# Bytes for the exponentials of the first cross attention, turned as pairs of keys and unpacked by GpSimd

**Trace summary.** How to read it: one execution, slowest core, us unless ns; L and a number is a source line. 1 busy time by engine, 2 the same in 40 slices (tenths; PEclk the granted TensorE clock), 3 DMA queues, 4 the chain that set the end, 5 groups by cost and what they waited for, 6 DMA issues and landing times. The chain is left out here.

```text
span 1574.6 us, 23902 instructions
## 1 busy us (share of the span) xinstructions
PE 1397.5 (89%) x8036; PEld 981.6 (62%) x8036; DVE 1095.3 (70%) x2239; ACT 865.7 (55%) x2299; POOL 444.6 (28%) x515
## 2 busy tenths in 40 slices
PE   7876989866999689998679899999998989999969
PEld 5653444434776347876557678787877446666657
DVE  4687989834666566664568776765663779999953
ACT  2446989842123355425444545545454579999831
POOL 2244000000000000530346325533500047777710
PEclk9986999977999789998789999999999999999979
DMA  4001999975340322300200000000002344433120
GB/s 147 1 1 41 180 182 186 185 176 166 112 162 0 78 63 41 109 1 1 68 14 14 14 14 2 14 1 1 1 1 69 101 146 121 117 102 104 41 80 8
DMA packets 192390, 112.89 MB, mean 72 GB/s; under 512 B 150233, under 2 KB 166617, under 8 KB 191628
## 3 DMA queue, kind: packets, MB, share of 16 engines
q1 hardware_dynamic: 192268, 111.35, 27.6%
HBM read 77.51 MB, written 0.26 MB: 49 GB/s over the span
## 5 line engine op out<-in xcount | busy, mean ns | idle before, releaser
L671 DVE TENSOR_REDUCE x_row_max<-banks 128x1 f32<-128x512 f32 x248 | 152.6, 682 | 14.3 <-PE banks L365 13.9
L574 ACT ACTIVATE x_v_full<-banks,x_neg_max,x_q_scale 128x1024 int16<-128x1024 f32 x128 | 153.3, 1202 | 14.8 <-DMA x_v_full<-x_v_full 7.8
L211 PE MATMUL banks<-a_w_ring,x_normed_T 128*128 128x512 f32 x320 | 148.0, 603 | 4.8 <-DVE a_r L3189 4.8
L2670 DVE TENSOR_TENSOR ctx_tokens<-ctx_tokens,banks 128x512 f32<-128x512 f32 x128 | 87.8, 686 | 82.1 <-ACT x_weights_T L2556 60.2
L2388 PE MATMUL banks<-ctx_tokens,x_kT 128*128 128x512 f32 x272 | 140.1, 602 | 2.9 <-ACT ctx_tokens L2550 2.3
L2409 PEld LDWEIGHTS banks<-x_v,x_weights_T 128*128 128x128 f32 x896 | 113.0, 194 | 20.8 <-issue 17.6
L2409 PE MATMUL banks<-x_v,x_weights_T 128*128 128x129 f32 x896 | 118.1, 278 | 2.1 <-ACT x_weights_T L2566 2.1
L365 PE MATMUL banks<-x_kT_parts,x_qT_int 64*128 64x512 bf16 x512 | 105.2, 409 | 7.0 <-DVE x_row_max L671 3.3
L2504 POOL TENSOR_TENSOR ctx_tokens<-ctx_tokens 128x512 f32<-128x512 f32 (+1 forms) x48 | 65.8, 1372 | 141.7 <-DVE ctx_tokens L2650 141.7
L426 PEld LDWEIGHTS banks<-x_v_full,x_v_int 128*16 128x16 f16 x1024 | 57.5, 91 | 75.8 <-DMA x_v_full<-x_v_full 41.9
L211 PEld LDWEIGHTS banks<-a_w_ring,x_normed_T 128*128 128x128 f32 x320 | 59.6, 194 | 69.4 <-issue 69.4
(11 more groups left out here) (527 smaller groups left out, 3240.8 us busy)
## 6 DMA issues: line engine op xcount, KB each, us to landing
a_w_ring<-in_L_attn_WB_T SPq DMA_DIRECT2D x16, 512.0 KB
a_w_ring<-in_L_attn_WC_T SPq DMA_DIRECT2D x16, 512.0 KB
f_w_gate_up<-in_L_ffn_gate_up SPq DMA_DIRECT2D x18, 352.0 KB
ctx_tokens<-in_ctx SPq DMA_DIRECT2D x16, 256.0 KB, 5.8
x_wq<-in_L_xattn_Wq_T SPq DMA_DIRECT2D x8, 512.0 KB, 3.7
a_w_ring<-in_L_attn_Wth_T SPq DMA_DIRECT2D x8, 512.0 KB
a_bias_ring<-in_L_attn_B_bias_perm SPq DMA_DIRECT2D x16, 256.0 KB
a_bias_ring<-in_L_attn_C_bias_perm SPq DMA_DIRECT2D x16, 256.0 KB
```

The costliest lines, as they stand in the source:

```text
L211: last = nc.tensor.matmul(out, lhsT, rhs, start=(i == 0), stop=(i == len(pairs) - 1))
L574: nc.scalar.activation(eb[:, q % RING], k.ps[:, 2 + 2 * (q % 2):4 + 2 * (q % 2), :].rearrange("p a n -> p (a n)"), ACT.Exp, bias=nb[:, v % ...
L671: nc.vector.reduce_max(mx[:, u % 2, i:i + 1], k.bank(MBANK[m % 3]), AX.X).then_inc(s.max_taken, 1)
L2670: nc.vector.tensor_tensor(flat(top), flat(top), bank, ALU.max).then_inc(s.maxed, 1)
```

**Timings so far.**

| what | value |
|---|---|
| time, median of 3 runs | 1578.74 us (1578.72 to 1583.26) |
| profiled execution, time / span | 1576.28 us / 1574.6 us |
| busy share of the span: PE, PEld, DVE, ACT, POOL | 89%, 62%, 70%, 55%, 28% |
| 120 to 200 us: PE, DVE, ACT, POOL busy; DMA share | 65.39, 66.86, 65.65, 18.73 us; 0.60 |
| 200 to 280 us: PE, DVE, ACT, POOL busy; DMA share | 70.99, 72.27, 71.83, 0.00 us; 0.96 |
| 300 to 320 us: PE, DVE, ACT busy; DMA share | 17.72, 17.58, 17.32 us; 1.07 |

**Reference program.**

```python
def _fq_unsigned(x, axis):
    s = jnp.max(x, axis=axis, keepdims=True) / 255.0
    s = jnp.maximum(s, 1e-08)
    q = jnp.clip(jnp.round(x / s), 0.0, 255.0) * s
    return x + jax.lax.stop_gradient(q - x)
...
attn = _fq_unsigned(attn, axis=-1)
```

**Change tried.** The exponentials are written as unsigned bytes, and two neighbouring keys form one two-byte element of the DMA transpose. GpSimd then converts each turned chunk from bytes to f16 in an order that puts even and odd keys apart, and TensorE waits for that copy. The value tiles are projected from the even and the odd keys of each pair of tiles to match. The ring has 8 slots instead of 6; the lag stays 6. The factor 2^24 falls away. In the key phase VectorE takes the second half of the last three pairs' turned keys in ScalarE's place, the maxima 4 to 7 of the first unit are spread over the phase's last steps, the four value copies on GpSimd come one step later, and ScalarE waits for GpSimd's memset only at its first output copy. In the last FFN the scales of the first block of columns are loaded in the stage before, into a tile of their own.

```diff
@@ -264,30 +265,42 @@
         bh = vflat[0:3, 24 * D:27 * D].bitcast(BF16).rearrange("p (r n) -> p r n", r=3)
-        RING = 6
-        rows = vflat.bitcast(I16)
-        eb = rows[:, 0:RING * CK].rearrange("p (r n) -> p r n", r=RING)
-        pt = rows[:, RING * CK:2 * RING * CK].rearrange("p (r a n) -> p r a n", r=RING, n=P)
-        pt16 = vflat.bitcast(F16)[:, RING * CK:2 * RING * CK].rearrange("p (r a n) -> p r a n", r=RING, n=P)
+        RING, LAG = 8, 6
+        half = RING * CK // 2
+        eb = vflat.bitcast(U8)[:, 0:RING * CK].rearrange("p (r n) -> p r n", r=RING)
+        pairs = vflat.bitcast(I16)[:, 0:half].rearrange("p (r n) -> p r n", r=RING)
+        pt = vflat.bitcast(I16)[:, half:2 * half].rearrange("p (r a n) -> p r a n", r=RING, n=P)
+        pt8 = vflat.bitcast(U8)[:, RING * CK:2 * RING * CK].rearrange("p (r a n e) -> p r a e n", r=RING, n=P, e=2)
+        pf = vflat.bitcast(F16)[:, 2 * half:4 * half].rearrange("p (r a e n) -> p r a e n", r=RING, e=2, n=P)
 
                  "vdiag_ready vscale_in_psum vscale_ready v_int_ready v_ready max_scores max_taken bias_ready exp_scores exp_done pT_used "
                  "attn_ready oT_ready o_in_psum attnT_in_psum attnT_ready out_in_psum zeroed "
         MBANK = (0, 1, 7)
         NCH = NU * NQC
-        LAG = RING
         n_ln = k.n
 
+        ALONE = NP - 3
+
+        def kt_taken(engine, j, i):
+
+            if j < ALONE:
+                engine.wait_ge(s.kT_taken, 2 * j + i + 1)
+            elif i == 0:
+                engine.wait_ge(s.kT_taken, 2 * ALONE + j - ALONE + 1)
+            else:
+                engine.wait_ge(s.kT_half_taken, j - ALONE + 1)
+
         def part(j, c):
         with signals(nc, k.pool, names) as s, nc.Block() as block:
 
@@ -302,8 +315,8 @@
                     if q >= RING:
-                        sp.wait_ge(s.pT_used, q - RING + 1)
-                    sp.dma_start_transpose(pt[:, q % RING], eb[:, q % RING]).then_inc(pT_loaded[q % RING], 16)
+                        sp.wait_ge(s.unpacked, q - RING + 1)
+                    sp.dma_start_transpose(pt[:, q % RING], pairs[:, q % RING]).then_inc(pT_loaded[q % RING], 16)
 
@@ -329,7 +342,8 @@
                         for c in range(DC):
-                            last = nc.tensor.matmul(k.bank(bank, P, D, i * D), k.ctxt[:, c, a:a + P], wkv[:, c, half * D:(half + 1) * D],
+                            keys = k.ctxt[:, c, 2 * j * P + i:2 * (j + 1) * P:2] if half else k.ctxt[:, c, a:a + P]
+                            last = nc.tensor.matmul(k.bank(bank, P, D, i * D), keys, wkv[:, c, half * D:(half + 1) * D],
                                                     start=False, stop=(i == 1 and c == DC - 1))
@@ -337,7 +351,7 @@
                         if j >= 1:
-                            pe.wait_ge(s.kT_taken, 2 * (j - 1) + i + 1)
+                            kt_taken(pe, j - 1, i)
                         tgt = k.ps[:, 4 + i, :].bitcast(BF16)
@@ -366,7 +380,8 @@
                 def first_max(i):
-                    pe.wait_ge(s.kT_taken, 4 * (i + 1))
+                    for half in range(2):
+                        kt_taken(pe, 2 * i + 1, half)
                     if i >= 2:
@@ -404,8 +419,11 @@
                         first_max((j - 9) // 2)
-                for i in range(4, 8):
-                    first_max(i)
+                    if j == NP:
+                        first_max(4)
+                        first_max(5)
+                    if j > NP:
+                        first_max(5 + j - NP)
 
@@ -418,12 +436,12 @@
                     lane = 32 * (v % 4)
-                    pe.wait_ge(pT_loaded[q % RING], 16 * (q // RING + 1))
+                    pe.wait_ge(s.unpacked, q + 1)
                     if c == 0 and v >= 4:
                         tile = CB * c + i
-                        last = nc.tensor.matmul(k.ps[lane:lane + HD, 6, 0:P], vq[:, tile, h * HD:(h + 1) * HD], pt16[:, q % RING, i],
+                        last = nc.tensor.matmul(k.ps[lane:lane + HD, 6, 0:P], vq[:, tile, h * HD:(h + 1) * HD], pf[:, q % RING, i // 2, i % 2],
                                                 start=(tile == 0), stop=(tile == NKT - 1))
@@ -504,12 +522,18 @@
                         nc.gpsimd.tensor_tensor(part(m, 2), kr[:, m % 2], part(m, 1), ALU.subtract).then_inc(s.parts_ready, 1)
-                    if NP // 2 + 4 <= j < NP // 2 + 8:
-                        g = j - NP // 2 - 4
+                    if NP // 2 + 5 <= j < NP // 2 + 9:
+                        g = j - NP // 2 - 5
                         pool.wait_ge(s.v_int_ready, g + 1)
                         nc.gpsimd.tensor_copy(vq[:, VG * g:VG * (g + 1)], vi[:, g]).then_inc(s.v_ready, 1)
-                pool.wait_ge(s.kT_taken, NKT)
+                kt_taken(pool, NP - 1, 0)
+                kt_taken(pool, NP - 1, 1)
                 nc.gpsimd.memset(ot[:], 0.0).then_inc(s.zeroed, 1)
+                for q in range(NCH):
+                    pool.wait_ge(pT_loaded[q % RING], 16 * (q // RING + 1))
+                    if q >= RING:
+                        pool.wait_ge(s.pT_used, q - RING + 1)
+                    nc.gpsimd.tensor_copy(pf[:, q % RING], pt8[:, q % RING]).then_inc(s.unpacked, 1)
 
@@ -520,7 +544,7 @@
                 def take_keys(j):
-                    for i in range(2):
+                    for i in range(1 if j >= ALONE else 2):
                         act.wait_ge(s.kT_in_psum, 2 * j + i + 1)
@@ -555,6 +579,8 @@
                     act.wait_ge(s.pT_used, NQC * (v + 1))
+                    if v == 0:
+                        act.wait_ge(s.zeroed, 2)
                     nc.scalar.copy(ot[lane:lane + HD, v // 4], k.ps[lane:lane + HD, 6, 0:P]).then_inc(s.oT_ready, 1)
@@ -562,7 +588,6 @@
                 act.wait_ge(s.v_ready, 4)
-                act.wait_ge(s.zeroed, 2)
                 for q in range(NCH):
@@ -659,8 +684,18 @@
                         first_max((j - 9) // 2)
-                for i in range(4, 8):
-                    first_max(i)
+
+                def take_half(j):
+                    dve.wait_ge(s.kT_in_psum, 2 * j + 2)
+                    a = (2 * j + 1) * P
+                    nc.vector.tensor_copy(kt[:, :, a:a + P], k.ps[:, 5, :].bitcast(BF16).rearrange("p (h n) -> p h n", n=P)).then_inc(s.kT_half_taken, 1)
+                for j in range(NP, NP + 3):
+                    take_half(j - 3)
+                    if j == NP:
+                        first_max(4)
+                        first_max(5)
+                    else:
+                        first_max(5 + j - NP)
 
@@ -688,8 +723,7 @@
                                                  rs[:, b].unsqueeze(2).to_broadcast([P, nh, HD]), ALU.mult))
-                    nc.vector.scalar_tensor_tensor(out=attn[:, b], in0=attn[:, b], scalar=float(2 ** 24), in1=vscale[:, 0],
-                                                   op0=ALU.mult, op1=ALU.mult).then_inc(s.attn_ready, 1)
+                    nc.vector.tensor_tensor(attn[:, b], attn[:, b], vscale[:, 0], ALU.mult).then_inc(s.attn_ready, 1)
                     dve.wait_ge(s.out_in_psum, b + 1)
@@ -2830,6 +2864,8 @@
                 sp.dma_start(wout[:], A["L3_attn_Wout_T"].rearrange("(c p) n -> p c n", p=P)).then_inc(k.w_loaded[10], 16)
+                for j in range(len(MATS)):
+                    sp.dma_start(k.first_scales[:, j], A["L3_ffn_scales_T"][j, :, 0:CW].unsqueeze(1).to_broadcast([8, 16, CW])).then_inc(k.p_loaded[0], 16)
                 for sem in old:
@@ -3255,7 +3291,7 @@
             def _(sp):
-                for c in range(NC):
+                for c in range(1, NC):
                     sl = slice(c * CW, (c + 1) * CW)
@@ -3313,8 +3349,9 @@
                     sl = slice(c * CW, (c + 1) * CW)
+                    by = k.first_scales[:, j] if c == 0 else scale[:, j, sl]
                     value = k.fp4[:, j, sl].bitcast(F8).rearrange("p (n v) -> p v n", v=2)
-                    nc.vector.scalar_tensor_tensor(out=wd[:, j, c % 2], in0=value, scalar=64.0, in1=scale[:, j, sl].unsqueeze(1).to_broadcast([P, 2, CW]),
+                    nc.vector.scalar_tensor_tensor(out=wd[:, j, c % 2], in0=value, scalar=64.0, in1=by.unsqueeze(1).to_broadcast([P, 2, CW]),
                                                    op0=ALU.mult, op1=ALU.mult).then_inc(s.w_ready, 1)
@@ -3454,6 +3491,7 @@
                 l3_xattn(k)
+        k.first_scales = k.sb("f3_first_scales", [P, len(MATS), CW])
         for stage in STAGES:
```

More of the change, by code:

```diff
@@ L15 @@
 U16 = mybir.dt.uint16
+U8 = mybir.dt.uint8
 F8 = mybir.dt.float8e4
@@ L111, in __init__ @@
         self.trig_ready = ctx.enter_context(nc.semaphore("trig_ready"))
-        self.pool = Pool(ctx.enter_context(nc.semaphore(f"signal_{i}")) for i in range(52))
+        self.pool = Pool(ctx.enter_context(nc.semaphore(f"signal_{i}")) for i in range(56))
         self.spare = Pool(ctx.enter_context(nc.semaphore(f"signal_b{i}")) for i in range(46))
@@ L266, in l0_xattn @@
```

(13 more changed lines are left out.)

**After the run.** The kernel now needs 1.1% less time.

The kernel after took 1561.76 us (median of 4 runs, 1559.6 to 1563.31) against 1578.73 us before (4 runs, 1577.45 to 1583.26). The ratio is 0.9888, 95% interval 0.9873 to 0.9904: faster by 17.0 us, interval 15 to 20 us. The profiled execution took 1562.25 us, its span is 1559.7 us.

The account below looks back on a forecast made before the run. It took three nearly level engines and transposes holding ring slots to bound attention, with VectorE full once the waits go. Gains of 3 (14 less 11), 5 and 4.7 us, 12.7 off 1578.7, gave 1566 us, range 1555 to 1577.

Parts of the forecast that it names:

- half the elements to turn make the waits for the transposes go: Attention stretch: with half as many two-byte elements turned, VectorE's and ScalarE's waits should go, gaining at most some 14 us.
- VectorE pays 11 us: Attention stretch: each head's bias tensor_scalar often meets a GpSimd copy, costing 0.3 to 0.4 us for each of 32 heads.
- The row that the prediction went by: Key phase: VectorE's small tensor_scalar L605 took 0.93 us instead of 0.35 to 0.42, ending just as GpSimd's instruction did.
- The copy's own cost: Attention stretch: GpSimd's added copy of 1024 elements per chunk takes 1.0 to 1.1 us, 4.2 us a head; GpSimd keeps up.
- The way to a slower time: Attention stretch: copies take 1.6 us instead of 1.05, the stage 205 us, the kernel 1589 us; chance of slower 0.08.
- The key phase's end: End of key phase: 3.6 us memset wait and 1.28 us table load leave the path; 5 us gained.
- The last FFN: Start of last FFN: second scales come first, so first products start one weight block and its wait earlier; 4.7 us.

**Why the prediction was right, and where its reasons were wrong.**

The time was forecast as 1566 us with a range of 1555 to 1577 and came out as 1561.8 us: right in direction and size. But the largest gain and the largest price in the sum, both in the attention stretch, were wrong and cancelled: 14 us less 11 us was forecast, 3 us, and the part alone gave 4.6 us. That this came out near was luck.

**The main cause.** The 17 us come from three parts that work in different places. Alone in the kernel before, the early load of the last FFN's first scales gave 3.9 us (interval 2.5 to 5.4), the rearranged end of the key phase 5.7 us (3.9 to 7.4), and the bytes with their unpacking 4.6 us (2.8 to 6.5). What the bytes gave came from 45 ns less time on each transpose in the queue that issues them, and that queue still held the attention stretch afterwards.

**That half the elements to turn make the waits for the transposes go, at most 14 us: this step failed.** VectorE still waited 8.2 us for scores instead of 13.9, and ScalarE 9.3 us. The step took the DMA engines, busy at 0.96, for what held the transposes up. It was the queue of SyncE, the engine that issues them: in the kernel before it spends 1262 ns on each of 128, and 93 ns lie between them; 124 of the 127 gaps were under 0.15 us in both kernels. Half the bytes bring 1262 ns down to 1217 ns, and the time from the first to the last of 128 transposes from 182.8 to 177.9 us: 4.9 us. With one transpose for two chunks of 1024 keys the old kernel with two-byte exponentials (int16), all its bytes kept and its DMA engines still at 0.96, fell from 1577.1 to 1560.0 us, as far as the whole change took it; the byte version, with the product 8 instead of 6 chunks behind the scores, fell to 1549.4 us (1551.7 us at 6). With half of each chunk left unturned and no unpacking at all, the int16 kernel gained 6.6 us only, since it had as many transposes as before.

**That VectorE pays 11 us, because the tensor_scalar that makes each head's bias waits for GpSimd's copy: this step failed too.** That instruction, 128x1, took 211 to 216 ns before and 211 to 215 ns after, also in the 16 of its 32 times in which it began in the middle of a copy. Here is its row after the change (shortest, median, longest ns):

```profile
L711 DVE TENSOR_SCALAR x_neg_max<-x_neg_max,x_q_neg_scale x32: 211/214/215, 142.9 to 317.6; 128x1 f32<-128x1 f32 x32
```

What was right is that wider instructions are held up. A 128x32 tensor_scalar put beside it took 181 to 183 ns in 19 of 31 times and 326 to 970 ns in the other 12, which began during a copy and ended 34 to 36 ns after it. The row that the prediction went by, 0.93 us beside a GpSimd instruction, was of this kind, and its delay was read too small: of the 16 such tensor_scalars of the key phase 11 took 180 to 182 ns before, and the other five, 342 to 932 ns, each ended 36 to 39 ns after a GpSimd instruction. So the 0.35 to 0.42 us that it set against 0.93 us were no undisturbed ones. The rows of the stretch show GpSimd's copy, and two VectorE instructions with both inputs in SBUF at the stretch's end (the last numbers are busy us and mean ns):

```profile
L536 POOL CAST x_v_full<-x_v_full 128x1024 f16<-128x1024 uint8 x128 | 131.8, 1042 | 52.4 <-DMA x_v_full<-x_v_full 50.7 <-PE banks L444 0.6
...
L717 DVE TENSOR_TENSOR x_res<-x_res,x_bp 128x256 f32<-128x256 f32 x2 | 1.3, 662 | 0.0
...
L726 DVE TENSOR_TENSOR x_attn<-x_attn,x_v_scale 128x256 f32<-128x256 f32 x1 | 1.1, 1135 | 0.0
```

The first multiplication with the values' scales (L726), beside GpSimd's copies, took 1135 ns against 424 ns before; the second one, after the last copy, took 424 ns. The two additions of the bias (L717) took 901 and 424 ns against 414 and 424 ns. The second one began 13 ns before a copy; there it was the copy that took longer, 1311 instead of 1040 ns. The error was to carry a delay over from a 128x32 to a 128x1 instruction. The Trainium skill, page "SBUF — State Buffer", section "Who interferes with whom", has VectorE contend with GpSimd in its two-port modes and with two SBUF inputs, and not otherwise; the delayed wide tensor_scalar and L726, and the reductions from PSUM that kept 680 ns beside GpSimd's copies, agree with it. Why the 128x1 tensor_scalar is spared no trace shows.

**The copy's own cost was right.** 1.0 to 1.1 us was worked out from a cast of 2048 elements in 1.89 us; it took 1042 ns. The way to a slower time, a copy of 1.6 us from byte reads at stride two, did not come.

**The key phase's end was about right, with one reason wrong.** 5 us were forecast, because GpSimd's memset and ScalarE's table load would leave the path and VectorE would take three of the last key copies. The memset left it, but the table load did not: it still stands ahead of the first exponential, 2.1 us of wait and 1.28 us of load. The trace of that part alone shows its first exponential 2.7 us earlier than before, so of the 5.7 us by the measured times (3.9 to 7.4) some may be scatter; where they come from stays open.

**The last FFN was right.** 4.7 us were forecast from an earlier start by one block of weights and its wait. The time from the last FFN's normalisation to the end went from 59.2 to 54.5 us with this part alone, 4.7 us, and the measured times give 3.9 us.

**What fell short of an answer.** Taken singly the parts add up to 14.2 us, together they gave 17.0, a difference that their intervals allow. Untouched stages differ by 2.5 to 3 us between single traces (104.7 or 107.6 us, 46.4 or 48.9 us), so where the rest comes from stays open.

**What to carry to other kernels.**

Count the issues of a queue before its bytes: a DMA queue whose issues follow one another with no gap (here 128 x 1.31 us, and 10 us for those that were held up, in a stretch of 178 us) is an engine at its limit, though no table of busy engines lists it. Then put more work into each issue, before the data is made smaller: turning two chunks at once gave 17 us in the old kernel with a loop of five lines, and with it the bytes were worth nothing (1549.3 us without and 1549.4 us with them, the rest of the change kept in both). And a delay read from one row may be carried only to an instruction of the same shape and operands, and is measured from the shortest time of that instruction, not from its neighbour in time.

**What the runs showed of the hardware.**

- SyncE's time on a DMA transpose from SBUF to SBUF grows far less than its size: 1217 ns for 128x512 two-byte elements, 1232 ns for 128x1024 where SyncE was half idle and 1262 ns where it was full, 1626 ns for 128x2048 (medians).
- A 16 KB instruction fetch (queue q8, about one for 14.5 us of this loop) coincides with a transpose in issue that takes 1.7 to 2.6 us instead of 1.22 us: 11 of 11 such ones lay within 0.8 us of a fetch, 10 us of the 178 us in the kernel after. With a third fewer matmuls there were 7 fetches instead of 11, and 9 long transposes. With pairs of chunks and bytes only 5 of 64 transposes were held up.
- The DMA engines' mean share of 0.96 did not mean that they were the limit: the same share stood beside 185 GB/s before and 202 GB/s with pairs of chunks.
- VectorE and GpSimd: a 128x32 float32 tensor_scalar in SBUF that began during a GpSimd copy of which more than 0.13 us was left ended 34 to 36 ns after it (12 of 31, 326 to 970 ns instead of 181); a 128x1 one was never held up (16 of 32 began in the middle of a copy, at most 215 ns). A 128x256 tensor_tensor with both inputs in SBUF took up to 1135 ns instead of 424, and where it began 13 ns before the copy, the copy took 1311 instead of 1040 ns.
